# Context products in three blocks a group, six exponential buffers, maximum chunks over all 128 rows

**Profile.** The page is one execution under the profiler, slowest core; times in us unless marked ns, Lnnn a source line. Parts: engine busy times, 40 slices in busy tenths (PEclk is TensorE's granted clock), DMA queues, the critical chain, the costliest instruction groups (busy, mean ns, idle before and its releaser), DMA issues.

```text
span 826.4 us, 10495 instructions
## 1 busy us (share of the span) xinstructions
PE 793.6 (96%) x3586; PEld 437.8 (53%) x3586; DVE 498.6 (60%) x747; ACT 389.4 (47%) x788; POOL 433.2 (52%) x226
## 2 busy tenths in 40 slices
PE   6999899999999999999999999999998999999996
PEld 4778544444444544444554444445443444767774
DVE  4246666767668387766767876676687643522224
ACT  3333245555554356554526655453455454324442
POOL 5100049638575656657566866636385777213431
PEclk9997899999999999999999999999999999999999
DMA  9520062030211022030600000000000005233315
GB/s 297 141 103 1 1 274 103 1 103 1 103 63 61 27 78 103 0 104 1 219 1 27 14 6 2 1 1 1 7 14 7 1 1 216 115 105 108 103 61 176
DMA packets 15589, 56.85 MB, mean 69 GB/s; under 512 B 2609, under 2 KB 9265, under 8 KB 14737
## 3 DMA queue, kind: packets, MB, share of 16 engines
q1 hardware_dynamic: 13280, 50.00, 18.0%
q0 software_dynamic: 2256, 6.18, 2.0%
HBM read 48.88 MB, written 26.12 MB: 91 GB/s over the span
## 4 chain that ended last, share of the span: by engine, by line
PE 90%; DVE 5%; ACT 3%; issue 1%; DMA 1%; SPq 0%; POOL 0%; ACTq 0%; DVEq 0%
PE ps L494 23%; PE ps L479 15%; PE ps L482 11%; PE ps L524 9%; PE ps L894 4%; PE ps L510 4%; PE ps L680 4%; PE ps L917 3%; DVE mxp L1359 2%; PE ps L584 2%; PE ps L538 2%; PE ps L811 1%; ACT big L975 1%; PE ps L656 1%; PE ps L843 1%
## 5 line engine op out<-in xcount | busy, mean ns | idle before, releaser
L975 ACT ACTIVATE big<-ps 128x512 f32<-128x512 f32 (+1 forms) x416 | 225.5, 593 | 232.1 <-PE ps L482 229.0
L1359 DVE TENSOR_REDUCE mxp<-ps 128x1 f32<-128x804 f32 x256 | 246.6, 991 | 127.2 <-PE ps L526 126.6
L1238 POOL TENSOR_TENSOR big<-big 128x1024 f32<-128x1024 f32 x96 | 248.5, 2588 | 70.0 <-ACT big L975 64.5
L494 PE MATMUL ps<-big,kvn 128*64 128x512 f32 (+1 forms) x832 | 203.0, 606 | 0.0
L479 PE MATMUL ps<-arr 128*128 128x512 f32 (+1 forms) x416 | 186.5, 448 | 6.3 <-ACT big L975 6.3
L482 PE MATMUL ps<-arr 128*128 128x512 f32 (+1 forms) x416 | 164.7, 396 | 0.2 <-DMA arr<-mrow 0.2
L1234 POOL TENSOR_TENSOR big<-big 128x1024 f32<-128x1024 f32 x16 | 38.1, 2381 | 209.7 <-ACT big L975 209.7
L479 PEld LDWEIGHTS ps<-arr 128*128 128x128 f32 (+1 forms) x416 | 76.6, 184 | 77.9 <-ACT big L975 39.0
L494 PEld LDWEIGHTS ps<-big,kvn 128*64 128x64 f32 (+1 forms) x832 | 49.8, 136 | 95.4 <-issue 77.4
L524 PEld LDWEIGHTS ps<-arr 64*128 64x128 f32 x256 | 42.0, 187 | 107.9 <-issue 78.1
L524 PE MATMUL ps<-arr 64*128 64x402 f32 x256 | 95.1, 420 | 3.6 <-ACT arr L983 1.8
(11 more groups left out here) (202 smaller groups left out, 838.4 us busy)
## 6 DMA issues: line engine op xcount, KB each, us to landing
sorted_x<-in_blank SPq DMA_DIRECT2D x16, 1032.0 KB, 7.0
wgu_sb<-in_wgu SPq DMA_DIRECT2D x1, 5632.0 KB, 17.4
big<-in_wdn SPq DMA_DIRECT2D x1, 4096.0 KB, 12.4
big<-sorted_x SPq DMA_DIRECT2D x31, 129.0 KB, 2.1
big<-in_wq SPq DMA_DIRECT2D x4, 512.0 KB, 17.3
big<-in_wo SPq DMA_DIRECT2D x4, 512.0 KB, 5.4
big<-placed_y SPq DMA_DIRECT2D x4, 512.0 KB, 5.6
sorted_x<-in_blank SPq DMA_DIRECT2D x1, 1935.0 KB, 13.9
```

Of the source, the lines that this page charges most:

```text
L494: last = mm(ps[64 * r:64 * r + 64, 2, :], kvn[0:m, (g // UNITS) % 2, kt, :], probs[0:m, n % 4, r * 512:r * 512 + 512], start=kt == 0, stop ...
L975: acts(probs[0:m, n % 4, half * 512:half * 512 + 512], ps[0:m, half, :], ACT.Exp).then_inc(s_exp, 1)
L1238: nc.gpsimd.tensor_tensor(accP, accP, probs[:, n % 4, :], ALU.add).then_inc(s_addP, 1)
L1359: V.reduce_max(mxp[:, t, half:half + 1], ps[:, 4 + 2 * half:6 + 2 * half, 0:CW], AX.XY).then_inc(s_mrd, 1)
```

**Old kernel.**

| | before |
|---|---|
| time, median of 3 | 825.71 us |
| profiled execution, its own time | 828.19 us |
| its span in the trace | 826.4 us |
| TensorE (PE) busy | 793.6 us, 96% |
| VectorE (DVE) busy | 498.6 us, 60% |
| ScalarE (ACT) busy | 389.4 us, 47% |
| GpSimd (POOL) busy | 433.2 us, 52% |
| granted TensorE clock, mean | 0.984 |
| chain that ended last | PE 90%, DVE 5%, ACT 3% |

**Task.**

```python
x = x + self_attention(layernorm(x))            # B=4, S=256, D=256
x = x + cross_attention(layernorm(x), ctx)      # the part that the change touches
x = x + ffn(layernorm(x))                       # 16 experts, top 2, and a shared one

# cross attention: H=16 heads, L=1601 keys, 64 dimensions
kv   = ctx * cos + rotate_half(ctx) * sin
q_r  = einsum('bshq,hqr->bhsr', q_big, W_qr)
k_r  = einsum('bld,hdr->bhlr', kv, W_kr)
attn = softmax(einsum('bhsr,bhlr->bhsl', q_r, k_r), axis=-1)
ctx_c = einsum('bhsl,bld->bhsd', attn, kv)
out  = (ctx_c through w_kc_kv and Wo)
```

**Modification.** Context products are issued in three blocks a group (tiles 8 to 12 of the group before at tile 0, tiles 0 to 3 at tile 4, tiles 4 to 7 at tile 8). Six exponential buffers take the place of four; two of them lie where part of the experts' down weights was loaded early, so the columns of those weights from 23040 on (`wdn_rest`) is loaded after the loop. A maximum chunk is two products over all 128 rows. The chunks are spread otherwise over the tiles, one each at tiles 4 and 8 ahead of the context block. VectorE's additions are made at tiles 0, 4 and 8.

```diff
@@ -109,7 +109,12 @@
         QRKR = big[0:96, 20992:23040].rearrange("p (h t n) -> p h t n", h=H // 2, t=2)
         KQ = part(23040, 24064, a=H)
         ctxn = part(0, 8192, a=G)
-        probs = part(8192, 12288, a=4)
+        prob_bufs = [big[:, at:at + 1024] for at in (8192, 9216, 10240, 11264, 23040, 24064)]
+        PR = len(prob_bufs)
+
+        def probs_of(n):
+            return prob_bufs[n % PR]
+
         accD = part(12288, 14336, a=2)
         accP = big[:, 14336:15360]
         nctx = big[:, 15360:15872]
@@ -136,6 +141,7 @@
         seen = sb("seen", [P, E])
         gate_c = sb("gate_c", [P, KD, E])
         wdn_sb = part(16896, 16896 + E * 2 * D)
+        WDN_EARLY = 23040 - 16896
         spare = xn[:, :, :, :].rearrange("p a t n -> p (a t n)")
         wsgu_sb = spare[:, 0:KD * 2 * SI].rearrange("p (k n) -> p k n", k=KD)
         wsdn_sb = kcos[:, :, :, :].rearrange("p a k n -> p (a k n)")[:, 0:NSI * D].rearrange("p (k n) -> p k n", k=NSI)
@@ -198,7 +204,7 @@
         for n in names:
             loads[n] = sem("ld_" + n)
         ld_ctx = sem("ld_ctx")
-        for n in ("wdn", "wsgu", "wsdn", "late", "wgu", "blank"):
+        for n in ("wdn", "wdn_rest", "wsgu", "wsdn", "late", "wgu", "blank"):
             loads[n] = sem("ld_" + n)
         ld_xt = [sem(f"ld_xt{i}") for i in range(XR)]
         ld_y = [sem(f"ld_y{i}") for i in range(4)]
@@ -335,15 +341,30 @@
 
         def scatters(g, kt):
             return g > 2 * UNITS and g % UNITS == 1 and kt in SCATTER_AT
-        CHUNKS = (1, 2, 1, 2, 1, 2, 1, 2, 1, 2, 1, 0, 0)
+        CHUNKS = (2, 1, 1, 1, 2, 1, 1, 1, 2, 1, 1, 0, 0)
+        AHEAD = {4: 1, 8: 1}
+        CONTEXTS = {0: (8, 13), 4: (0, 4), 8: (4, 8)}
+        ADDS_AT = {0: (9, 12), 4: (1,), 8: (5,)}
         KPREP_AT = {(1, 5): 0, (1, 8): 1, (2, 5): 2, (2, 8): 3}
-        assert sum(CHUNKS) == NCHUNK
+        assert sum(CHUNKS) + sum(AHEAD.values()) == NCHUNK
 
         def projects(g):
             return g and g % UNITS == 0
 
         def chunks_beside(kt):
-            return range(sum(CHUNKS[:kt]), sum(CHUNKS[:kt + 1]))
+            lo = sum(CHUNKS[:kt]) + sum(n for at, n in AHEAD.items() if at <= kt)
+            return range(lo, lo + CHUNKS[kt])
+
+        def chunks_ahead(kt):
+            lo = chunks_beside(kt).start
+            return range(lo - AHEAD.get(kt, 0), lo)
+
+        def contexts_at(g, kt):
+            lo, hi = CONTEXTS.get(kt, (0, 0))
+            if (g, kt) == (G - 1, KT - 1):
+                lo, hi = CONTEXTS[0][0], KT - 1
+            base = KT * (g if kt else g - 1)
+            return range(base + lo, base + hi) if base >= 0 else range(0)
 
         def prepares_keys(g, kt):
             return g // UNITS + 1 < B and (g % UNITS, kt) in KPREP_AT
@@ -404,7 +425,7 @@
             for g in range(-1, G - 1):
                 if g == 0:
                     sp.wait_ge(s_bank, len(bank_jobs))
-                    load("wdn", wdn_sb, wdn)
+                    load("wdn", wdn_sb[:, 0:WDN_EARLY], wdn[:, 0:WDN_EARLY])
                     load("wsgu", wsgu_sb, wsgu)
                     load("late", lc, late_c)
                 if 1 <= g <= 8:
@@ -429,6 +450,10 @@
 
             sp.wait_ge(s_sc, 2 * KT * G)
             load("wgu", wgu_sb[:, :], wgu)
+            sp.wait_ge(s_pv, KT * G)
+            sp.wait_ge(s_addP, ADDS_P * G)
+            sp.wait_ge(s_addD, ADDS_D * G - 1)
+            load("wdn_rest", wdn_sb[:, WDN_EARLY:], wdn[:, WDN_EARLY:])
 
             def landed(t):
                 sp.wait_ge(s_ysc[t % YR], 16 * (t // YR + 1))
@@ -492,7 +517,7 @@
                 for r in range(2):
                     pe.wait_ge(s_exp, 2 * n + r + 1)
                     last = mm(ps[64 * r:64 * r + 64, 2, :], kvn[0:m, (g // UNITS) % 2, kt, :],
-                              probs[0:m, n % 4, r * 512:r * 512 + 512], start=kt == 0, stop=kt == KT - 1)
+                              probs_of(n)[0:m, r * 512:r * 512 + 512], start=kt == 0, stop=kt == KT - 1)
                 last.then_inc(s_pv, 1)
 
             def project_queries(g):
@@ -515,16 +540,21 @@
                 c = NCHUNK * g + i
                 if i == 0:
                     pe.wait_ge(s_qhi, g + 1)
+                    if g < UNITS:
+                        evacuated(pe, ("K", 3))
+                    else:
+                        pe.wait_ge(s_klo, 4 * (g // UNITS))
                 if i == 1:
                     pe.wait_ge(s_qlo, g + 1)
                 if i >= 2 or g:
                     pe.wait_ge(s_mrd, c - 1)
                 t, half = divmod(i, 2)
                 b2, at = (g // UNITS) % 2, half * CW
-                mm(ps[:, 4 + 2 * (c % 2), 0:CW], Q1[0:64, g % 2, t * P:(t + 1) * P],
-                   kcat[0:64, b2, at:at + CW], start=True, stop=True)
-                mm(ps[:, 5 + 2 * (c % 2), 0:CW], Q1[64:128, g % 2, t * P:(t + 1) * P],
-                   kcat[64:128, b2, SPLIT + at:SPLIT + at + CW], start=True, stop=True).then_inc(s_mch, 1)
+                for part_of in range(2):
+                    lo = part_of * SPLIT + at
+                    last = mm(ps[:, 4 + 2 * (c % 2) + part_of, 0:CW], Q1[:, g % 2, t * P:(t + 1) * P],
+                              kcat[:, b2, lo:lo + CW], start=True, stop=True)
+                last.then_inc(s_mch, 1)
 
             def transpose_max(g):
                 pe.wait_ge(s_mx, g + 1)
@@ -546,7 +576,7 @@
                 for r in range(2):
                     mm(ps[64 * r:64 * r + 64, 3, :], ones64[:, :], accD[:, g % 2, r * 512:r * 512 + 512], start=True, stop=False)
                 for r in range(2):
-                    mm(ps[64 * r:64 * r + 64, 3, :], ones64[0:LAST, :], probs[0:LAST, n % 4, r * 512:r * 512 + 512],
+                    mm(ps[64 * r:64 * r + 64, 3, :], ones64[0:LAST, :], probs_of(n)[0:LAST, r * 512:r * 512 + 512],
                        start=False, stop=False)
                 pe.wait_ge(s_addP, ADDS_P * G)
                 for r in range(2):
@@ -757,11 +787,11 @@
                         transpose_max(g + 1)
                     if kt == KT - 1 and g + 2 < G:
                         project_queries(g + 2)
-                    if kt == 0 and g:
-                        context(KT * g - 1)
-                    elif kt and kt % 2 == 0:
-                        context(KT * g + kt - 2)
-                        context(KT * g + kt - 1)
+                    if g + 1 < G:
+                        for i in chunks_ahead(kt):
+                            max_chunk(g + 1, i)
+                    for n in contexts_at(g, kt):
+                        context(n)
                     if kt == 2 and g:
                         add_up(g - 1)
                     if g + 1 < G:
@@ -909,6 +939,7 @@
                 pe.wait_ge(s_hTc, t + 1)
                 if t == 0:
                     arrived(pe, "wdn")
+                    arrived(pe, "wdn_rest")
                 if t == 1:
                     pe.wait_ge(s_x3, B)
                 if t >= 2:
@@ -963,16 +994,16 @@
 
             def exponentials(g, kt):
                 n, m = KT * g + kt, P if kt < KT - 1 else LAST
-                if n >= 4:
-                    act.wait_ge(s_pv, n - 3)
-                    g4, kt4 = divmod(n - 4, KT)
+                if n >= PR:
+                    act.wait_ge(s_pv, n - PR + 1)
+                    g4, kt4 = divmod(n - PR, KT)
                     if kt4 in ON_DVE:
                         act.wait_ge(s_addD, ADDS_D * g4 + released(ON_DVE, kt4))
                     else:
                         act.wait_ge(s_addP, ADDS_P * g4 + released(ON_POOL, kt4))
                 for half in range(2):
                     act.wait_ge(s_sc, 2 * n + half + 1)
-                    acts(probs[0:m, n % 4, half * 512:half * 512 + 512], ps[0:m, half, :], ACT.Exp).then_inc(s_exp, 1)
+                    acts(probs_of(n)[0:m, half * 512:half * 512 + 512], ps[0:m, half, :], ACT.Exp).then_inc(s_exp, 1)
 
             def query_high(g):
                 act.wait_ge(s_qp, g + 1)
@@ -1231,11 +1262,11 @@
                 if at == 1:
                     if g:
                         pool.wait_ge(s_acc, g)
-                    nc.gpsimd.tensor_tensor(accP, probs[:, (KT * g + ON_POOL[0]) % 4, :], probs[:, n % 4, :],
+                    nc.gpsimd.tensor_tensor(accP, probs_of(KT * g + ON_POOL[0]), probs_of(n),
                                             ALU.add).then_inc(s_addP, 1)
                 else:
                     pool.wait_ge(s_addP, ADDS_P * g + at - 1)
-                    nc.gpsimd.tensor_tensor(accP, accP, probs[:, n % 4, :], ALU.add).then_inc(s_addP, 1)
+                    nc.gpsimd.tensor_tensor(accP, accP, probs_of(n), ALU.add).then_inc(s_addP, 1)
 
             def combine(g):
                 pool.wait_ge(s_addD, ADDS_D * (g + 1))
@@ -1379,10 +1410,10 @@
                 if at == 1:
                     if g >= 2:
                         dve.wait_ge(s_sum, g - 1)
```

(14 more changed lines are left out.)

**Predicted.** TensorE was taken as the bound (busy 96%, 90% of the chain). Net 1.4 us a group less work, minus 0.5 and 0.2 of waits, left 0.7 in 15 groups, 10.5; less 1.5 in the last: 825.7 - 9 = 817 us, range 803 to 829.

**After the run.** The edit cost 3.5% of the run time.

After the change the kernel takes 853.26 us (median, 850.18 to 854.36), beside 824.3 us before (four runs): ratio 1.0348, 95% interval 1.0287 to 1.0409. It is slower by 3.5%; the profiled execution's span grew from 826.4 to 850.7 us.

What follows compares the result with a forecast made beforehand.

Steps and rivals of the forecast that it cites:

- That TensorE pays for changing tile shape, and the change saves it: Score products after a maximum chunk: ten of 13 tiles save 0.19 us each, 1.9 us a group.
- The chunks become 0.9 us a group dearer: Maximum chunks on TensorE: two full-height products of 402 columns cost 0.38 us every time, 16 chunks about 0.9 us dearer.
- Fewer entries into the context products, 0.4 us: Context products on TensorE: three blocks a group instead of seven, four fewer entries at about 0.1 us, saving 0.4.
- 0.5 us a group of waits for the exponential: TensorE waiting for ScalarE's exponential, with two score banks: 0.5 us a group of the saving lost.
- The cycle of 1.4 us: Score tiles and ScalarE's exponential, with two score banks: a cycle takes about 1.4 us.
- the 1.34 us of work in a tile with one chunk: TensorE in the group loop: tiles with one maximum chunk now hold 1.34 us, beside the exponential's cycle.
- 0.2 us a group for the additions: VectorE's additions of tiles 9 and 12, now after the query subtraction: next chunks and sum wait 0.2 us more.
- The tail addition: VectorE's addition run with those of tiles 9 and 12; took 2.06 us before, and keeping that would stall chunks and sum.
- The last group gives back 1.5 us: The last of 16 groups, which has no maximum chunks: gives back 1.5 us of the saving.
- The way to slower that was named: Tail addition keeps 2.06 us: chunks and sum stall about 1 us a group, exponential's cycle another 1; about 835 us.

**Why the prediction was wrong.**

The forecast was 817 us, from 825.7, and 803 to 829 as the range; the kernel takes 853.26. The cause is shown: collecting the context products in blocks left TensorE waiting for ScalarE's exponential at most tiles with one chunk, and VectorE's additions, moved to the tiles of the blocks, delayed the reductions of the maximum. With only the additions put back where they were, the kernel took 839.03 us (ratio to before 1.0212); with the context products and chunks put back in their places as well, 824.1 (1.0004). The full-height chunks alone took 824.05 us (0.9997).

- **That TensorE pays for changing tile shape, and the change saves it: right, but smaller.** Forecast 1.9 us a group for the scores. With the full-height chunks alone, which leave seven places with context products, the scores fell by 1.37, from 14.51 to 13.14 us: four score products ahead of context products took 1.02 us and not 1.15, so they saved 0.13 and not 0.19.
- **The chunks become 0.9 us a group dearer: mis-sized.** A product of 402 columns was priced at 0.19 us, in proportion to its columns. It holds TensorE for about 0.20 to 0.21, and the chunks rose by 1.61, from 5.13 to 6.74 us. Saving and price then cancel, which the kernel with full-height chunks alone confirms.
- **Fewer entries into the context products, 0.4 us: right** (12.09 to 11.62 us). The query projection, which now meets no context block, gave another 0.28 that was not forecast.
- **0.5 us a group of waits for the exponential: the step that failed.** The cycle of 1.4 us was right (1.40 where the first score starts on time), and so was the 1.34 us of work in a tile with one chunk. What was missed is what happens when work falls short by less than 0.1: the first score product starts late and holds TensorE 0.34 instead of 0.23 us, its result comes later, and the next cycle is 1.50. None of that is printed as idle; it sits in the scores (14.04 us a group, against 13.14 with the full-height chunks alone) and the chunks (7.23 against 6.74). With an exponential of half the columns the changed kernel fell to 826.17 us (one run) and its group from 37.09 to 35.53; 1.48 us of that are in the scores, the chunks and the printed wait for ScalarE, three times the term. The kernel before with the same shorter exponential took 830.75 (one run), so it was not held by it.
- **0.2 us a group for the additions: mis-sized, and at another place.** The tail addition did not keep its 2.06 us (1.35 on the mean, GpSimd being mostly idle beside it), and the chunk at tile 1 did not wait for it. The addition at tile 4 did the damage: it took 2.47 us, where before the same one took 1.22, and TensorE waited 0.67 us for the reductions behind it. Putting the additions back gave 0.88 us a group.
- **The row of maxima was not in the sum.** Before, a context pair of 1.87 us stood between the transpose of the maxima and the scores that need them; now its DMA is late by 0.23 us a group, and by 1.81 us in the last group, where no projection follows the transpose.
- **The last group gives back 1.5 us: it took 7.1 more.** From the last transpose to the end of the last context product it went from 33.5 to 40.6 us. About 2 of the 7.1 are the context products of two tiles that moved in from the first group. The waits grew by 1.81 us for the maxima and by 0.8 for the exponential (1.52 to 2.33). And after the wait for the maxima, in which TensorE stood idle, the granted clock fell, as these stretches of after show (us, busy time of TensorE, its weight loads, VectorE, ScalarE and GpSimd, then the clock):

```profile
676.00:679.00 3.00, 1.00 (x4) 0.27 (x2) 2.27 (x3) 1.08 (x2) 2.86 (x2) 0.89 0.02 4
679.00:687.00 8.00, 7.92 (x23) 2.72 (x23) 3.15 (x4) 1.20 (x2) 5.44 (x5) 0.62 0.00 0
687.00:712.00 25.00, 22.93 (x93) 10.61 (x92) 13.39 (x12) 14.50 (x31) 16.35 (x7) 1.00 0.00 1
```

  The five context tiles in that stretch took 6.7 us, against 4.5 in the other groups. The clock fell there in all four traces with the blocks in place, and in none of the five without them.
- **The way to slower that was named** (a stall of chunks and sum of 1 us, another 1 us for the exponential's cycle, 835 us) had both halves in kind, but the stall came at tile 4 (0.67 us) and the cycle took 1.48; slower by over 1% had a chance of 0.12, and the measured time is 18 us beyond the 835.

The stretch ahead of the groups, 4.65 us shorter in the trace of after (101.47 and 96.82 us), goes with the granted clock and not with the change. From 49 to 91 us the mean clock was 0.76 before and 1.00 after. In after it came up later at the start: six products took 4.19 us (from 16.80) where thirteen of the same line of code took 5.85 before (from 14.82). With only the additions put back, and the rest of the change in place, the clock was 1.00 from 49 to 91 us as well, sixteen of these products took 7.13 us (from 14.21), and the stretch took 92.88 us.

How the loss splits between places and additions stays open, since it depends on the order of undoing: with the places put back first, and the additions left, the kernel took 902.12 us, because TensorE then waited 4.11 us a group for the reductions.

**What to carry to other kernels.**

Work that looks like a costly change of shape may be the cover of a round trip to another engine: before collecting it in blocks, compare the round trip (here 1.4 us with two score banks) with the work that is left in each step, and ask for a margin. Here a shortfall of less than a tenth of a microsecond cost more than itself, and it was found in distances from start to start and in a longer first product, not in printed idle time. Work moved on a second engine has to be placed together with what the first engine asks of it: here the moved additions without the moved context products (902.12 us) were worse than both moves together (853.26).

**What the runs showed of the hardware.**

- A score product that starts late, after a wait for the exponential, holds TensorE for 0.34 us (467.48 to 467.82 us in the trace of after), one in a stream for 0.23 (450.53 to 450.76), with no change of shape. The Trainium skill, TensorE: Matmul & The Clock Gate, Step-by-step: what each phase is for, says that in a stream the drain of one matmul overlaps the fill of the next, which an isolated one cannot use; the trace agrees with that picture.
- Two full-height products of 402 columns (0.40 to 0.42 us) took longer than two 64-row ones, which ran at the same time (in the trace of before a second pair followed the first by 0.29 us), but not twice as long.
- The addition of 128 by 1,024 at tile 4 took VectorE 1.22 us before and 2.46 on the mean after, where it now runs beside GpSimd's work; GpSimd's product of 128 by 512 there went from 1.35 to 2.19 us on the mean. GpSimd's timeline of after:

```profile
459.01 2.62 POOL L1269 TENSOR_TENSOR big<-big 128x1024 f32<-128x1024 f32 x1
461.59 2.26 POOL L1280 TENSOR_TENSOR big<-big 128x512 f32<-128x512 f32 x1
```

  VectorE's addition, from 460.25 to 462.72 us in that trace, ended 1.09 us after GpSimd's addition, and GpSimd's product (461.59 to 463.85) 1.13 us after VectorE's addition, as if each had waited for the one that began before it. The Trainium skill, SBUF — State Buffer, Terms, says that the two engines arbitrate for a shared pair of ports and the loser waits; the rows agree, but no run here isolates it.
